# Block-diagonal queries of a decoder layer: from sixteen DMA transfers per batch to masked ScalarE writes

## What was changed

ScalarE writes the diagonal buffers itself. A buffer now has four slots of 112 columns instead of eight: the heads of partitions 0 to 63 and those of 64 to 127 share the slots. Slot h is the projection in PSUM times a column `slot_scale[:, h]`, which holds 0.25 on the partitions of the two heads of the slot and 0 on the others; for cross-attention the bias is masked likewise. Self-attention's queries take four operations where one was, cross-attention's eight where two were. The sixteen transfers of a batch, their semaphores and the clearing of the buffers are gone. No score tile is contracted over both halves now; tiles 3 and 10, whose rows lie in both halves, are written by two matmuls of 64 rows each.

```diff
-        qd_self = sb("qd_self", [P, DC, HPC, T])
+        qd_self = sb("qd_self", [P, DC, SLOTS, T])        # SLOTS = 4, HALF = 64
-        qd = [sb(f"qd{p}", [P, DC, HPC, T]) for p in range(2)]
+        qd = [sb(f"qd{p}", [P, DC, SLOTS, T]) for p in range(2)]
...
-            def spread(dst, src, done):
-
-                for h in range(HPC):
-                    rows = slice(HD * h, HD * h + HD)
-                    sp.dma_start(dst[rows, :, h, :], src[rows, 0:DC, :]).then_inc(done, 16)
-
...
-                    is_drained(sp, "g0", A, "qk")
-                    spread(qd_self, qk_s, qd_self_in)
...
-                if A:
-                    is_drained(sp, "g0", A, "q")
-                    spread(qd[A.par], q2_s, qd_in)
...
-                            nc.scalar.activation(qk_s[:, 0:DC, :], two(g0), ACT.Copy, scale=SCALE)
-                            copy(qk_s[:, DC:2 * DC, :], g0[:, DC * T:2 * DC * T].rearrange("p (c t) -> p c t", c=DC))\
+                            for h in range(SLOTS):
+                                nc.scalar.activation(qd_self[:, :, h, :], two(g0), ACT.Copy, scale=slot_scale[:, h:h + 1])
+                            copy(kT_self[:, :, :], g0[:, DC * T:2 * DC * T].rearrange("p (c t) -> p c t", c=DC))\
                                 .then_inc(g0_drained, 1)
...
                             for c in range(DC):
-                                last = nc.scalar.activation(q2_s[:, c, :], g0[:, T * c:T * c + T], ACT.Identity,
-                                                            bias=bqs_s[:, c:c + 1], scale=SCALE)
+                                for h in range(SLOTS):
+                                    last = nc.scalar.activation(qd[A.par][:, c, h, :], g0[:, T * c:T * c + T], ACT.Identity,
+                                                                bias=bq_slot[:, c, h:h + 1], scale=slot_scale[:, h:h + 1])
                             last.then_inc(g0_drained, 1)
...
+            def by_head(dst, qd_, t, keys_):
+
+                c, first = t // TPC, P * (t % TPC)
+                cols = qd_[:, c, :, :].rearrange("p h t -> p (h t)")
+                if t % TPC == TPC // 2:
+                    mm(dst[0:HALF, :], [(cols[0:HALF, first:first + HALF], keys_[0:HALF, c, :])])
+                    return mm(dst[HALF:P, :], [(cols[HALF:P, 0:HALF], keys_[HALF:P, c, :])])
+                rows = rows_of(t)
+                first -= SLOTS * T * (rows.start // HALF)
+                return mm(dst, [(cols[rows, first:first + P], keys_[rows, c, :])])
...
-                    t = TILE_ORDER[2 * s + j]
-                    c, rows = t // TPC, rows_of(t)
-                    lhs = qd[seq.par][rows, c, :, :].rearrange("p h t -> p (h t)")[:, P * (t % TPC):P * (t % TPC) + P]
-                    mm(s_ps[j][:, 0:NK], [(lhs, kT[seq.par][rows, c, :])]).then_inc(s_filled[j], 1)
+                    by_head(s_ps[j][:, 0:NK], qd[seq.par], TILE_ORDER[2 * s + j], kT[seq.par]).then_inc(s_filled[j], 1)
...
-                        pe.wait_ge(qd_in, A.at(DIAG, DIAG))
-                        is_drained(pe, "g0", A, "k0")
+                        is_drained(pe, "g0", A, "q")
...
-                            pe.wait_ge(qd_self_in, A.at(DIAG, DIAG))
                             self_scores(A, 0)
```

More of the change, by code:

```diff
@@ L14 @@
 HPC = P // HD
+SLOTS = HPC // 2
+HALF = P // 2
 ROWS = NH * T
@@ L115, in decoder_kernel @@
         bq_s, bk_s, bv_s, rb1_s = (sb(n, [P, DC]) for n in ("bq_s", "bk_s", "bv_s", "rb1_s"))
-        bqs_s = sb("bqs_s", [P, DC])
+        slot_pair = sb("slot_pair", [P, 2, SLOTS])
+        slot_scale = sb("slot_scale", [P, SLOTS])
+        bq_slot = sb("bq_slot", [P, DC, SLOTS])
         bproj_s, bo_s = sb("bproj_s", [T, D]), sb("bo_s", [T, D])
@@ L126, in decoder_kernel @@
         ctxT_s = sb("ctxT_s", [P, DC, NK])
-        qk_s = sb("qk_s", [P, 2 * DC, T])
+        kT_self = sb("kT_self", [P, DC, T])
         v_s = sb("v_s", [T, NH * HV + SPILL])
-        qd_self = sb("qd_self", [P, DC, HPC, T])
+        qd_self = sb("qd_self", [P, DC, SLOTS, T])
         nmax_self = sb("nmax_self", [P, TILES])
@@ L136, in decoder_kernel @@
         x1T = sb("x1T", [P, DC, T])
-        q2_s = attT
         x1b = [sb(f"x1b{p}", [T, D]) for p in range(2)]
-        qd = [sb(f"qd{p}", [P, DC, HPC, T]) for p in range(2)]
+        qd = [sb(f"qd{p}", [P, DC, SLOTS, T]) for p in range(2)]
         kT = [sb(f"kT{p}", [P, DC, NK]) for p in range(2)]
@@ L183, in decoder_kernel @@
         x_in, ctx_in = sem("x_in"), sem("ctx_in")
-        qd_self_in, qd_in = sem("qd_self_in"), sem("qd_in")
         out_done = sem("out_done")
@@ L207, in decoder_kernel @@
         dve_step = sem("dve_step")
-        const_zero = sem("const_zero")
+        const_zero, slot_step = sem("const_zero"), sem("slot_step")
         banks = {"g0": (g0, G0_USES, g0_filled, g0_drained), "g1": (g1, G1_USES, g1_filled, g1_drained),
@@ L244, in decoder_kernel @@
         W_FFN_IN = 16 * len(ffn_loads)
-        CONSTS = 13
-        DIAG = 16 * HPC
+        CONSTS = 10
         block = ctx.enter_context(nc.Block())
@@ L294, in _ @@
             for p in range(2):
-                nc.gpsimd.memset(qd[p][:, :, :, :], 0.0).then_inc(consts, 1)
                 nc.gpsimd.memset(vx[p][:, :], 1.0).then_inc(consts, 1)
-            nc.gpsimd.memset(qd_self[:, :, :, :], 0.0).then_inc(consts, 1)
             pool.wait_ge(const_zero, 1)
@@ L300, in _ @@
                                     base=0, pattern=[[-1, P]], channel_multiplier=1).then_inc(consts, 1)
+            nc.gpsimd.memset(slot_pair[:, :, :], SCALE).then_inc(slot_step, 1)
+            pool.wait_ge(slot_step, 1)
+            nc.gpsimd.affine_select(out=slot_pair[:, :, :], in_=slot_pair[:, :, :], compare_op=ALU.is_ge, fill=0.0,
+                                    base=0, pattern=[[-HALF, 2], [-HD, SLOTS]], channel_multiplier=1).then_inc(slot_step, 1)
+            pool.wait_ge(slot_step, 2)
+            nc.gpsimd.affine_select(out=slot_pair[:, :, :], in_=slot_pair[:, :, :], compare_op=ALU.is_ge, fill=0.0,
+                                    base=HD - 1, pattern=[[HALF, 2], [HD, SLOTS]], channel_multiplier=-1).then_inc(slot_step, 1)
+            pool.wait_ge(slot_step, 3)
+            nc.gpsimd.tensor_tensor(slot_scale[:, :], slot_pair[:, 0, :], slot_pair[:, 1, :], ALU.add).then_inc(consts, 1)
             nc.gpsimd.memset(picks[:, :], 0.0).then_inc(const_zero, 1)
@@ L310, in _ @@
             pool.wait_ge(w_in, W_IN)
-            nc.gpsimd.tensor_scalar(bqs_s[:, :], bq_s[:, :], SCALE, None, ALU.mult).then_inc(const_step, 1)
+            nc.gpsimd.tensor_tensor(bq_slot[:, :, :], bq_s[:, :].unsqueeze(2).to_broadcast([P, DC, SLOTS]),
+                                    slot_scale[:, :].unsqueeze(1).to_broadcast([P, DC, SLOTS]), ALU.mult).then_inc(const_step, 1)
             def rstd(n, seq):
@@ L791, in self_scores @@
                             continue
-                        t = SELF_ORDER[at]
-                        c, rows = t // TPC, rows_of(t)
-                        lhs = qd_self[rows, c, :, :].rearrange("p h t -> p (h t)")[:, P * (t % TPC):P * (t % TPC) + P]
-                        ins = mm(banks[which][0][:, T * n:T * n + T], [(lhs, qk_s[rows, DC + c, :])])
+                        ins = by_head(banks[which][0][:, T * n:T * n + T], qd_self, SELF_ORDER[at], kT_self)
                         if at in (2 * half * GROUP + GROUP - 1, min(TILES, (2 * half + 2) * GROUP) - 1):
```

## What the kernel has to compute

```python
q, k, v = split(einsum('btc,oc->bto', x, W_qkv))          # 16 heads of 16
attn = softmax(einsum('bhqd,bhkd->bhqk', q, k) * 0.25)    # 112 keys, the mask covers all
x = layernorm(x + proj(attn @ v))
Q = heads(x @ Wq.T + bq); K = heads(ctx @ Wk.T + bk); V = heads(ctx @ Wv.T + bv)
scores = einsum('bhsd,bhnd->bhsn', Q, K) / 4              # 375 keys
topk_scores, topk_indices = top_k(scores, 32)
x = layernorm(x + (softmax(topk_scores) @ V[topk_indices]) @ Wo.T + bo)
logits = silu(x @ rw1 + rb1) @ rw2 + rb2                  # best 2 of 8 experts, softmax
y = x + sum_e w[e] * (silu(x @ ew1[e] + eb1[e]) @ ew2[e] + eb2[e])
x = layernorm(x + y)
```

## Where the time went without the edit

| | |
|---|---|
| time, median of 3 runs | 1181.63 us |
| time of the profiled execution | 1181.67 us |
| span of the profile | 1179.5 us |
| TensorE (PE) busy | 1073.4 us, 91% |
| VectorE (DVE) busy | 1026.2 us, 87% |
| ScalarE (ACT) busy | 798.8 us, 68% |
| GpSimd (POOL) busy | 460.9 us, 39% |
| on the chain that ended last | PE 50%, DVE 20%, ACT 14%, issue of transfers by SyncE (SPq) 4%, DMA 3% |
| transfers into the diagonal buffers | 128 for self-attention, 128 for cross-attention, median 1.8 us each from issue to landing |

### Its profile

The page is one execution under the profiler, slowest core; times in us unless marked ns, Lnnn a source line. Parts: engine busy times, 40 slices in busy tenths (PEclk is TensorE's granted clock), DMA queues, the critical chain, the costliest instruction groups (busy, mean ns, idle before and its releaser), DMA issues.

```text
span 1179.5 us, 24973 instructions
## 1 busy us (share of the span) xinstructions
PE 1073.4 (91%) x8452; PEld 862.7 (73%) x8452; DVE 1026.2 (87%) x3156; ACT 798.8 (68%) x1982; POOL 460.9 (39%) x710
## 2 busy tenths in 40 slices
PE   2668789999999999999999999999999999989797
PEld 1445567877878787777877777778777777777685
DVE  0189999999999999999999999999989999999510
ACT  1234458687776869686877869686867869685642
POOL 3012233435263444435252534434352534434233
PEclk8666779999999999999999999999989999999899
DMA  3034101010100101010100001010101001000000
GB/s 113 3 110 204 29 1 31 1 32 3 30 5 8 28 5 31 6 30 1 30 5 25 10 7 29 5 30 1 33 3 30 6 7 28 5 5 6 1 5 4
DMA packets 23677, 27.94 MB, mean 24 GB/s; under 512 B 14488, under 2 KB 20352, under 8 KB 23296
## 3 DMA queue, kind: packets, MB, share of 16 engines
q1 hardware_dynamic: 22240, 16.63, 5.2%
q10 hardware_dynamic: 1312, 9.73, 2.0%
HBM read 20.83 MB, written 1.84 MB: 19 GB/s over the span
## 4 chain that ended last, share of the span: by engine, by line
PE 50%; DVE 20%; ACT 14%; issue 7%; SPq 4%; DMA 3%; POOL 1%; ACTq 0%; DVEq 0%; POOLq 0%
PE y_ps L833 16%; PE g L761 9%; DVE topn L647 8%; DVE left L655 7%; PE z_ps L761 7%; PE s_ps L761 5%; PE t_ps L819 5%; SPq L256 4%; ACT e_all L427 2%; ACT e_left L419 2%; PE g L803 2%; DMA qd_self<-qk_s 2%; ACT hid L454 2%; DVE top L641 2%; DVE left L651 1%
## 5 line engine op out<-in xcount | busy, mean ns | idle before, releaser
L655 DVE MATCH_REPLACE8 left<-topn,left 128x375 f32<-128x375 f32 x672 | 353.4, 533 | 0.0
L647 DVE MAX8 topn<-left 128x8 f32<-128x375 f32 x672 | 344.6, 540 | 3.8
L331 POOL TENSOR_TENSOR e_all<-e_all,e_left 128x375 f32<-128x375 f32 x224 | 216.5, 988 | 103.1 <-ACT e_left L419 102.9
L833 PE MATMUL y_ps<-ew_s,hid 128*112 128x256 f32 x1024 | 240.5, 385 | 0.0
L833 PEld LDWEIGHTS y_ps<-ew_s,hid 128*112 128x112 f32 x1024 | 177.2, 179 | 40.0 <-issue 3.4
L402 ACT ACTIVATE pT<-t_ps 125x384 f32<-125x384 f32 x224 | 112.9, 504 | 117.4 <-PE t_ps L819 115.6
L324 POOL TENSOR_TENSOR nmax<-top,minus_one 128x2 f32<-128x2 f32 x112 | 21.3, 191 | 375.1 <-DVE top L641 373.4
L819 PEld LDWEIGHTS t_ps<-ident,e_all 128*125 128x125 f32 x672 | 99.1, 195 | 73.5 <-issue 67.3
L350 POOL TENSOR_TENSOR hid<-hid,gate_bc 128x448 f32<-128x448 f32 x128 | 141.2, 1136 | 10.5 <-ACT gate_bc L402 10.5
L819 PE MATMUL t_ps<-ident,e_all 128*125 128x128 f32 x672 | 126.8, 299 | 18.6 <-ACT pT L402 17.5
L641 DVE MAX8 top<-s_ps 128x8 f32<-128x375 f32 x224 | 113.2, 545 | 26.0 <-PE s_ps L761 25.6
(11 more groups left out here) (127 smaller groups left out, 1449.5 us busy)
## 6 DMA issues: line engine op xcount, KB each, us to landing
ew_s<-in_ew ACTq DMA_DIRECT2D x2, 4096.0 KB
ctxT_s<-in_ctxT SPq DMA_DIRECT2D x16, 375.0 KB, 3.3
qd_self<-qk_s SPq DMA_DIRECT2D x128, 14.0 KB, 1.8
qd<-attT SPq DMA_DIRECT2D x128, 14.0 KB, 1.8
x<-in_x SPq DMA_DIRECT2D x16, 112.0 KB, 2.3
x0T<-in_xT SPq DMA_DIRECT2D x16, 112.0 KB, 2.1
out_x<-xo SPq DMA_DIRECT2D x16, 112.0 KB, 1.9
wqkv_s<-in_wqkv SPq DMA_DIRECT2D x1, 768.0 KB, 5.1
```

The source lines that it names most:

```text
L331: nc.gpsimd.tensor_tensor(e_all[p][:, j, :], e_all[p][:, j, :], e_left[:, j, :], ALU.subtract)\
L647: found[j] = step(nc.vector.max(topn[:, j, :], left[p][:, j, :]))
L655: ins = nc.vector.match_replace(left[p][:, j, :], topn[:, j, :], left[p][:, j, :], LOWEST)
L833: last = nc.tensor.matmul(y_ps[0:T, 0:D], hid[:, e, c, :], ew2_s[:, e, c, :], start=False, stop=(e == NE - 1 and c == HC - 1))
```

## Expected

VectorE and TensorE were taken to share the loop's bound, so only their idle time could be won: 1181.6 - 10.4 - 11.7 + 15.6 + 1.3 = 1176.4 us; predicted 1176 us, between 1162 and 1191.

## Timing with the edit

New time over old: 1.0318, so slower.

The kernel became slower: 1220.67 us (median of 4 runs, 1218.87 to 1224.58) against 1181.41 us for the kernel before in the same comparison (4 runs); the ratio is 1.0318, with a 95% interval of 1.0276 to 1.0361. The profiled execution took 1218.87 us, the forecast was 1176 us with a range up to 1191.

The account below looks back on a forecast made before the run.

Parts of the forecast that it names:

- What bounds the loop: Steady loop: VectorE (64.10 us busy) and TensorE (63.52) share the bound of a 65.45 us period; ScalarE has 49.78 us of work.
- Six more operations, at most 1.9 us, of which 1.2 reach TensorE: 15.6 us in all: ScalarE behind the cross query projection: six added small operations per batch, 1.2 us reaching TensorE in each of 13 iterations.
- Where the delay strikes: At ScalarE's copy of the probabilities out of PSUM: hardly any slack, as TensorE's next transposes begin almost at once.
- Up to 11.7 us back from the later waits for self-attention's transfers: TensorE's ten later waits for self-attention's diagonal queries, after the longest: removing them returns up to 11.7 us.
- The start: 10.4 us: First batch: longest waits for self queries (7.6 us) and cross queries (3.8) return, less about 1.0 for three self copies.
- Two half matmuls: 0.1 us a period: Two straddling score tiles become pairs of half-size matmuls whose strips overlap: 0.1 us per iteration, 1.3 us in all.
- The way to the other side that the forecast named, 1202 us: Loop takes all 1.9 us, half matmuls run serially (0.5 us), none of 11.7 returns; slower by over 0.5%: chance 0.23.

## Looking back

### Why the prediction was wrong

The main cause of the 39 us is six more operations for each batch, put into ScalarE's queue where it had no room for them. They stand right ahead of a copy of probabilities out of PSUM, and from there to the next batch's self queries and the copies after them ScalarE's queue was already full in the kernel before:

```profile
core 0: us, PE busy (x) PEld busy (x) DVE busy (x) ACT busy (x) POOL busy (x), PEclk, DMA share, GB/s
574.85:590.70 15.85, 15.06 (x134) 13.56 (x132) 15.54 (x52) 15.79 (x40) 5.43 (x12) 1.00 0.18 49
```

ScalarE (the fourth busy time) worked 15.79 of 15.85 us there, though it was idle for a quarter of the whole period. The chain of waits of the kernel before stays on ScalarE in this stretch, down to the copy of the self queries (the last line):

```profile
575.23 0.78 ACT e_left L419 x2
...
577.27 1.28 ACT L579
...
578.96 1.59 ACT hid L463
...
582.88 0.38 ACT pT L402
...
587.89 0.24 ACT qk_s L507
```

Between the copy behind the writes (573.58 us) and this stretch ScalarE is idle for 0.74 us, but it waits there for transposes of TensorE that themselves wait for that copy, so this idle time moves with the copy and absorbs nothing. In kernels that made only two or four of the eight cross writes of a batch, and in one that made all eight, the period was 66.0, 66.7 and 68.1 us: each write added its own 0.34 us, six of them 2.05 us, 27 us over 13 periods.

The eight-write figure is that of a kernel whose TensorE had needless matmuls to do in the pause that the late copy leaves it. Without them the period was 68.6 us, as TensorE's clock fell to 1.2 GHz behind the pause of 2.27 us: another 0.5 us in a usual period, and 1.9 us in two periods in which the matmuls behind it ran longest at that clock. The remaining 0.6 us a period (66.0 against 65.4) belongs to the scale columns, the self copies and the half-size pairs. The whole loop can be divided in the same way: from the start of the first top-32 search to that of the last the traces take 1034.9 us before, 1039.1 with two writes, 1068.1 with eight and the needless matmuls, and 1078.6 as changed. So six writes make 29.0 us, the clock 10.5 and the rest 4.2, together 43.7; the start gives back 8.7 us, and the end costs 2.3. The rest is less than 13 times 0.6, as the kernel before has single longer periods, one of 68.5 us. There is one trace of each kernel.

Step by step:

- **What bounds the loop.** The forecast said that VectorE and TensorE, 64.1 and 63.5 us busy of 65.45, share the bound, and set ScalarE's 49.8 us beside them as the smaller sum. As an average that was true; in the stretch behind the new work it was false, as the busy times and the chain above show, and both were in the trace of the kernel before. The forecast did see that ScalarE has hardly any slack at the writes themselves; it did not follow the queue beyond them.
- **Six more operations, at most 1.9 us, of which 1.2 reach TensorE: 15.6 us in all.** This step failed by most. The six took 2.19 us more (2.81 against 0.62) in the timeline, 2.05 of it reached the period, and nothing was absorbed: 27 to 29 us. The bound of 1.9 was too low because each write reads its scale from a column of SBUF: in a full queue a write took 0.34 us, and `hid` operations of the same function and the same 128x112, with a bias column and a constant scale, 0.25 us (four in 0.99 us). The Trainium skill, page "ScalarE: Activation LUTs", section "What ACT_TABLE_LOAD costs", puts about 93 ns on each such per-partition operand; the 0.09 us between these rows agrees.
- **Where the delay strikes.** The forecast looked for it at one place, TensorE's transposes behind the copy. There it did strike, but it was not to be healed there: with the pause filled by useful matmuls it fell from 2.27 to 0.31 us, and the kernel still took 1213.26 us, since TensorE then waited 1.61 us at the router for ScalarE. A late queue is met again at its later products.
- **The clock.** It was left out of the sum. In the period of the change that begins at 578 us the granted clock was 0.50 for three microseconds behind the pause, and the value matmuls took 4.29 us in place of 2.75. The Trainium skill, page "TensorE: Matmul & The Clock Gate", section "HAM oscillation — how this bites in real kernels", describes waits that recur in each turn of a loop and leave each burst to start at the lower clock, there waits for transfers of about 3 to 5 us; here the trace shows the same behind 2.27 us. Local loss and cost differ: 1.5 us of matmul time were lost there, but the period lost 0.5, as ScalarE was late in any case.
- **Up to 11.7 us back from the later waits for self-attention's transfers.** Of these waits 4.6 us was the second batch's, at 73 us, with few batches in flight, and only 7.1 us came later. The waits went, the time did not come back. With the self copies alone on ScalarE, which removes just these waits, the loop took 1033.7 us from the first to the last top-32 search, against 1034.9, and a usual period 65.7 us against 65.4. TensorE got there earlier only to wait for others: in the loop its waits for VectorE's attention output grew from 4.2 to 7.5 us, and new ones came for ScalarE's output of `hid`, the experts' first layer (4.6 us).
- **The start: 10.4 us.** It gave 8.7 us; the first search began at 54.1 us in place of 62.8. This term was about right and is what makes the self half alone a gain of 0.9% (1175.3 us, ratio 0.9912): there the first search began at 53.3 us.
- **Two half matmuls: 0.1 us a period.** In the chain the step with both pairs of the cross scores took 1.41 us after and 1.26 us before, 0.15 us. The halves overlap nearly in full. This term was about right.

The way to the other side that the forecast named, 1202 us, had two of the three things that came true: all of the added ScalarE time reaches the loop, and none of the 11.7 us returns. Its third, that the half matmuls run one after the other, did not happen; the clock, which it lacked, did.

The rival that ScalarE's total work bounds the loop fell with the self copies: 1.1 us more work on ScalarE, a period only 0.3 us longer. They stand where the 7 us of issues and landing went away, at the end of the full stretch, so they say nothing of how much room it has. What the runs leave open is how the 0.6 us a period that are there with only two cross writes divide, beyond the 0.3 of the self side; the two writes with a scale column held the queue 0.66 us, the two with a constant scale 0.47, which would be 0.2 of it.

### What to carry to other kernels

An engine's room is read from the stretch in which new work is put, not from its share of the span: here ScalarE was 76% busy over the period and over 99% in those 16 us, and each write added ahead of them lengthened the period by its full time. Transfers that take 7 us but run beside the engines can be cheaper than 2 us of work in a full queue; with the chain of waits, ask what the next binding chain is once they are gone. When a wait is filled and the time does not fall, look for the next product of the same late queue.

### What was unexpected of the hardware

A pause of TensorE of 2.27 us was followed by a fall of the granted clock from 1.00 to 0.50 in every full period of the change: the value matmuls took 3.8 to 5.3 us there, with a median of 631 ns for one against 380 ns before. With the cross writes alone the pause was 2.28 us, and behind one of them, at 386 us, the clock stayed at 1.00: the value matmuls took 2.75 us, and that period was the shortest of that kernel's full ones, 67.8 us. With only four of the eight cross writes made the pause was 0.93 us, and the period's clock stayed at 1.00. Needless matmuls in the pause kept the clock up and made the kernel some 1% faster than the change (ratios 1.0195 and 1.0318 to the kernel before, in two comparisons).
